# A rebuilt order of work in the token-routing stage, with the low halves of the expert weights subtracted on GpSimd

### What is the reference?

```python
nx = _ln(xk.reshape(-1, 640), ln_pre_g, ln_pre_b)
shared = _swiglu(nx, shared_w12, shared_w3)
probs = softmax(nx @ router_w.T + router_b)
w, idx = top_k(probs, 2); w = w / sum(w)
combine = sum(one_hot(idx, 8) * w[..., None], axis=1)
hid = einsum('td,efd->tef', nx, experts_w12)
gate, val = split(hid, 2)
eo = einsum('teh,eoh->teo', silu(gate) * val, experts_w3)
out = _ln(shared + einsum('teo,te->to', eo, combine), ln_post_g, ln_post_b)
```

### Which lines change?

In the route stage the weights come as one array, in 18 halves of 896 columns, loaded into two buffers by DMAs that ScalarE issues; the low halves are subtracted on GpSimd, between its groups of scatters, and no longer on VectorE. The down product, the logits of a token tile, the softmax and the choice of experts trail the batch by a step, the slots by up to two; groups are now two, two, two, one and one batches. The inverse root of the layer norm is Exp(-0.5 Ln(v + eps)) on ScalarE with a Newton step of three operations, in place of Sqrt, a reciprocal and four more. The table of blocks is computed at the end of the route stage, and the rows of the tokens after the first two splits of the expert stage. The shared rows of batches 0 and 1 of the key/value stage are loaded in the expert stage; in the key/value stage the weights are split earlier, and batch 1 is summed after the split of batch 0.

The diff, cut to its core:

```diff
+def newton(link, dve, ve, rs, tmp):
+
+    link(dve.scalar_tensor_tensor(out=tmp, in0=rs, scalar=-0.5, in1=rs, op0=ALU.mult, op1=ALU.mult))
+    link(dve.tensor_tensor(tmp, tmp, ve, ALU.mult))
+    link(dve.scalar_tensor_tensor(out=rs, in0=tmp, scalar=1.5, in1=rs, op0=ALU.add, op1=ALU.mult))
...
+
+    NB, XR, RW = 2, 3, 2
+    GROUPS = ((0, 1), (2, 3), (4, 5), (6, ), (7, ))
+    GROUP_OF = {u: q for q, us in enumerate(GROUPS) for u in us}
+    NPIECES = 2 * (E + 1)
+    HALF = (KT1 * 256 + D) // 2
...
-        raw = sb("raw", [P, 1792])
-        xn = sb("xn", [TP, XR, BT, K1])
+        raw = sb("raw", [P, RW, HALF])
+        xns = [sb(f"xn{z}", [TP, BT, K1]) for z in range(XR - 1)] + [xn_last]
...
+        def parts(i):
+
+            c, slot = ORDER[i // 2], i % RW
+            f_hi, f_lo = (w[:, c].rearrange("p k n -> p (k n)") for w in (w1_hi, w1_lo))
+            if i % 2 == 0:
+                return [(f_hi[:, 0:HALF], f_lo[:, 0:HALF], raw[:, slot, :])]
+            left = KT1 * 256 - HALF
+            return [(f_hi[:, HALF:], f_lo[:, HALF:], raw[:, slot, 0:left]), (w2_hi[:, c], w2_lo[:, c], raw[:, slot, left:])]
+
+        def through(i):
+
+            return 3 * (i // 2) + 1 + 2 * (i % 2)
...
-            def weights(i):
-                if i:
-                    sp.wait_ge(wlo_done, 2 * i)
-                c = ORDER[i]
-                sp.dma_start(raw_w1(i), w1[c].rearrange("(k p) n -> p k n", p=P)).then_inc(w_in, 16)
-                sp.dma_start(raw_w2(i), w2[c]).then_inc(w_in, 16)
-
...
+            def split_w(i):
+                for z, (hi, lo, src) in enumerate(parts(i)):
+                    pool.wait_ge(whi_done, through(i) - len(parts(i)) + z + 1)
+                    nc.gpsimd.tensor_tensor(lo, src, hi.bitcast(F32), ALU.subtract).then_inc(wlo_done, 1)
+
+            def scatter(q):
                 pool.wait_ge(slots_done, q + 1)
                 if q:
                     pool.wait_ge(summed, q)
                 nc.gpsimd.tensor_tensor(small[:, 0:1], small[:, 1:2], small[:, 1:2], ALU.add).then_inc(summed, 1)
                 for r in range(2):
-                    for t in range(q * PAIR, (q + 1) * PAIR):
+                    for t in range(*tiles_of(q).indices(NT)):
                         pool.indirect_dma_start(ids_d, bass.IndirectOffsetOnAxis(ap=slots[:, r, t:t + 1], axis=0),
                                                 idw[:, r, t, :], None).then_inc(ids_out, 16)
+
+            split_w(0)
+            split_w(1)
+            for b in range(B):
+                split_w(2 * b + 2)
+                split_w(2 * b + 3)
+                for q in ended(b - 2):
+                    scatter(q)
+            for q in range(GROUP_OF[B - 2], len(GROUPS)):
+                scatter(q)
...
+            for b in range(B - 1):
+                transposes(b + 1, 0)
+                transposes(b + 1, 1)
+                if b:
+                    token_logits(b - 1)
+                else:
+                    pe.wait_ge(wlo_done, through(1))
                 shared_half(b, 0)
...
+                transposes(b + 1, 2)
+                if b:
+                    down(b - 1)
+                transposes(b + 1, 3)
+                for q in ended(b - 2):
+                    ranks(q)
+                shared_half(b, 1)
+                transposes(b + 1, 4)
                 router_logits(b)
-                if nxt:
-                    transposes(b + 1, 3)
-                shared_half(b, 1)
-                if nxt:
-                    transposes(b + 1, 4)
-                token_logits(b)
-                down(b)
-            ranks(B // 2 - 1)
-            pe.wait_ge(rank_done, B // 2)
+            b = B - 1
...
-                a.activation(rs[:], ve[:], ACT.Sqrt).then_inc(sqrt_done, 1)
+                a.preload_act_table_set("natural_log_exp_and_others")
+                a.activation(rs[:], mv[:, :, 1], ACT.Ln, bias=eps[:, 0:1]).then_inc(ln_done, 1)
+                act.wait_ge(ln_done, u + 1)
+                a.activation(rs[:], rs[:], ACT.Exp, scale=-0.5).then_inc(root_done, 1)
...
+            def load_w(i):
+                if i >= RW:
+                    act.wait_ge(wlo_done, through(i - RW))
+                at = slice(i % 2 * HALF, (i % 2 + 1) * HALF)
+                act.dma_start(raw[:, i % RW, :], w[ORDER[i // 2], :, at]).then_inc(w_in[i % RW], 16)
+
             def split_w(i):
-                act.wait_ge(w_in, 32 * (i + 1))
-                a.activation(w1_hi[:, ORDER[i]], raw_w1(i), ACT.Copy).then_inc(whi_done, 1)
-                a.activation(w2_hi[:, ORDER[i]], raw_w2(i), ACT.Copy).then_inc(whi_done, 1)
+                act.wait_ge(w_in[i % RW], 16 * (i // RW + 1))
+                for hi, lo, src in parts(i):
+                    a.activation(hi, src, ACT.Copy).then_inc(whi_done, 1)
+                if RW <= i + 1 < NPIECES:
+                    load_w(i + 1)
...
+            load_w(0)
+            load_w(1)
+            act.wait_ge(eps_set, 1)
             root(0)
...
             a.activation(r_hi[:], r_raw[:], ACT.Copy).then_inc(rhi_done, 1)
+            root(1)
             split_w(0)
-            root(1)
-            for b in range(B):
-                nxt = b + 1 < B
-                if nxt:
-                    split_x(b + 1, 0)
-                    split_x(b + 1, 1)
-                    split_x(b + 1, 2)
-                copy_logits(b)
-                if nxt:
-                    split_x(b + 1, 3)
-                gate(b)
-                if nxt:
-                    split_x(b + 1, 4)
-                hidden(b)
+            split_w(1)
+            for b in range(B - 1):
+                split_x(b + 1, 0)
+                split_x(b + 1, 1)
+                split_x(b + 1, 2)
+                if b:
+                    keep(b - 1)
+                split_x(b + 1, 3)
+                split_w(2 * b + 2)
                 if b + 2 < B:
                     root(b + 2)
-                if b % 2:
-                    act.wait_ge(mx_done, b // 2 + 1)
-                    a.activation(pr[:], key[:], ACT.Exp).then_inc(ex_done, 1)
-                keep(b)
-                split_w(b + 1)
+                for q in ended(b - 1):
+                    softmax(q)
+                gate(b)
+                split_x(b + 1, 4)
+                hidden(b)
+                split_w(2 * b + 3)
+                copy_logits(b)
+            b = B - 1
+            softmax(GROUP_OF[b - 1])
+            copy_logits(b)
+            keep(b - 1)
+            split_w(2 * b + 2)
+            gate(b)
+            softmax(GROUP_OF[b])
+            hidden(b)
+            split_w(2 * b + 3)
+            keep(b)
             act.wait_ge(acc_out, 16 * B)
...
-            def split_w(i):
-                c = ORDER[i]
-                dve.wait_ge(whi_done, 2 * i + 1)
-                v.tensor_tensor(w1_lo[:, c], raw_w1(i), w1_hi[:, c].bitcast(F32), ALU.subtract).then_inc(wlo_done, 1)
-                dve.wait_ge(whi_done, 2 * i + 2)
-                v.tensor_tensor(w2_lo[:, c], raw_w2(i), w2_hi[:, c].bitcast(F32), ALU.subtract).then_inc(wlo_done, 1)
...
+            for b in range(B - 1):
+                ahead = b + 2 < B
+                split_x(b + 1, 0)
+                if ahead:
+                    statistics(b + 2, 0)
+                for q in ended(b - 2):
+                    choose(q, 1)
+                    count(q)
+                    weights(q)
+                split_x(b + 1, 1)
+                if ahead:
+                    statistics(b + 2, 1)
+                for q in ended(b - 1):
+                    softmax(q)
+                split_x(b + 1, 2)
+                if ahead:
+                    statistics(b + 2, 2)
+                    variance(b + 2)
+                split_x(b + 1, 3)
+                if ahead:
                     normalise(b + 2)
-                if b % 2:
-                    choose(b // 2)
-                split_w(b + 1)
-            find_slots(B // 2 - 1)
+                for q in ended(b - 2):
+                    find_slots(q)
+                hidden(b)
+                split_x(b + 1, 4)
+                split_h(b)
+                for q in ended(b - 1):
+                    choose(q, 0)
+            b = B - 1
+            two, one, nil = GROUP_OF[b - 2], GROUP_OF[b - 1], GROUP_OF[b]
+            choose(two, 1)
+            count(two)
+            weights(two)
+            softmax(one)
+            find_slots(two)
+            choose(one, 0)
+            choose(one, 1)
+            count(one)
+            hidden(b)
+            weights(one)
+            softmax(nil)
+            find_slots(one)
+            split_h(b)
+            choose(nil, 0)
+            choose(nil, 1)
+            count(nil)
+            weights(nil)
+            find_slots(nil)
             dve.wait_ge(count_full, 1)
-            v.tensor_copy(routes["count"][:], rank[:, 0:E])
+            top(v.tensor_copy(routes["count"][:], rank[:, 0:E]))
+            dve.wait_ge(wlo_done, through(NPIECES - 1))
```

(272 more changed lines are left out.)

162 lines of the change are left out of this document (60 added, 102 removed).

### What does the profiler show before the change?

One profiled execution on the slowest core, in us unless ns is written; L12 is line 12 of the kernel. 1 busy time (PEld: TensorE's weight loads), 2 busy tenths in 40 slices (PEclk: granted clock), 3 DMA queues, 4 the chain that ended last, 5 costly groups with the idle time before them and its releaser, 6 DMA issues. The chain is left out here.

```text
span 2373.4 us, 34839 instructions
## 1 busy us (share of the span) xinstructions
PE 2004.8 (84%) x12066; PEld 1796.4 (76%) x12066; DVE 1256.7 (53%) x2841; ACT 983.9 (41%) x1843; POOL 388.0 (16%) x454
## 2 busy tenths in 40 slices
PE   4655499609996999999999999739599999977998
PEld 3544399506775989898899899638499999976997
DVE  4545355358882664554655645424466666633533
ACT  4544366314552543333434333212366666642111
POOL 0223433222200000110100101110211212211520
PEclk9777699859998999999999999859799999988999
DMA  4443366454643331322303211141567767647641
GB/s 143 136 127 104 89 182 182 148 154 132 203 144 128 99 125 46 75 60 67 68 34 81 75 47 40 38 131 62 197 228 246 239 228 249 228 152 195 192 155 34
DMA packets 152134, 312.27 MB, mean 132 GB/s; under 512 B 36951, under 2 KB 51447, under 8 KB 152001
## 3 DMA queue, kind: packets, MB, share of 16 engines
q1 hardware_dynamic: 108392, 226.76, 29.1%
q0 software_dynamic: 35040, 59.24, 9.8%
q10 hardware_dynamic: 8568, 24.50, 3.2%
HBM read 210.63 MB, written 99.62 MB: 131 GB/s over the span
## 5 line engine op out<-in xcount | busy, mean ns | idle before, releaser
L77 PE MATMUL ex_gu<-ex_x_hi,ex_w_hi 128*128 128x256 f32 x744 | 210.7, 283 | 3.8 <-issue 3.8
L1681 ACT ACTIVATE q_ex<-q_qp,q_minus 128x376 f32<-128x376 f32 x128 | 73.4, 573 | 333.8 <-PE q_qp L79 333.8
L79 PE MATMUL ex_gu<-ex_x_hi,ex_w_lo 128*128 128x256 f32 x744 | 210.6, 283 | 0.0
L78 PE MATMUL ex_gu<-ex_x_lo,ex_w_hi 128*128 128x256 f32 x744 | 209.9, 282 | 0.0
L1754 DVE SCALAR_TENSOR_TENSOR q_sq<-q_qp,q_more,q_ex 128x376 f32<-128x376 f32 x128 | 77.8, 608 | 244.2 <-ACT q_ex L1684 243.7
L77 PE MATMUL q_qp<-q_x_hi,q_wq_hi 128*128 128x376 f32 x512 | 172.5, 337 | 18.7 <-DMA q_kv_lo<-kv_lo 18.2
L78 PE MATMUL q_qp<-q_x_lo,q_wq_hi 128*128 128x376 f32 x512 | 172.3, 337 | 0.0
L79 PE MATMUL q_qp<-q_x_hi,q_wq_lo 128*128 128x376 f32 x512 | 172.1, 336 | 0.0
L77 PE MATMUL q_wp<-q_wo_hi,q_a_hi 128*125 128x512 f32 x384 | 163.6, 426 | 0.0
L78 PE MATMUL q_wp<-q_wo_lo,q_a_hi 128*125 128x512 f32 x384 | 153.6, 400 | 0.0
L79 PE MATMUL q_wp<-q_wo_hi,q_a_lo 128*125 128x512 f32 x384 | 152.9, 398 | 0.0
(11 more groups left out here) (402 smaller groups left out, 5926.0 us busy)
## 6 DMA issues: line engine op xcount, KB each, us to landing
ex_w_raw<-ffn_w SPq DMA_DIRECT2D x31, 1408.0 KB
ex_w_raw<-ffn_w SPq DMA_DIRECT2D x31, 512.0 KB
y<-ex_y ACTq DMA_DIRECT2D x31, 512.0 KB
tok_y<-te_y SPq DMA_DIRECT2D x27, 512.0 KB, 5.1
tr_xn<-x SPq DMA_DIRECT2D x8, 937.5 KB
tok_xn<-tr_xn SPq DMA_DIRECT2D x8, 937.5 KB
xT_hi<-kv_x_hi SPq DMA_DIRECT2D x8, 752.0 KB
xT_lo<-kv_x_lo SPq DMA_DIRECT2D x8, 752.0 KB
```

The source lines that it names most:

```text
L77: eng.matmul(out, w_hi, x_hi, start=first, stop=False)
L78: eng.matmul(out, w_hi, x_lo, start=False, stop=False)
L79: return eng.matmul(out, w_lo, x_hi, start=False, stop=last)
L1681: a.activation(ex[:, z, :], qp[:, z, 0:BN], ACT.Relu, bias=minus[:, h:h + 1], scale=-1.0).then_inc(neg_done, 1)
```

### What were the times without the change?

| | |
|---|---|
| median of 3 runs | 2373.6 us (2372.28 to 2375.35) |
| the profiled execution's own time | 2375.04 us |
| its span | 2373.4 us |
| mean granted TensorE clock | 0.918 |
| busy share of the span: PE, DVE, ACT, POOL | 84%, 53%, 41%, 16% |

### What did the forecast say?

The prediction took the route stage to be bound by handovers between compute engines, none of them full. Its terms, 42 - 8 - 8 + 6 + 14 = 46 us saved, gave 2328 us, range 2303 to 2354.

### Faster or slower?

Run time stayed within half a per cent, up by 0.41%.

| | us | |
|---|---|---|
| before, median of 7 runs beside the changed kernel | 2373.6 | 2372.18 to 2380.07 |
| changed kernel, median of 7 runs | 2384.24 | 2379.02 to 2390.78 |
| ratio | 1.0041 | 95% interval 1.0027 to 1.0055 |
| profiled execution of the changed kernel: own time, span | 2382.1, 2380.4 | clock 0.919 |

A forecast was written before the change was run, and what follows sets the result against it.

The forecast's parts named there:

- a chain of handovers between compute engines: Route stage: engines hold 13 to 16 us of a 24 us step; about 18 us expected, seven steps saving about 42 us.
- The premise that no engine was full: Route stage, 100 to 150 us: DVE busy 26.2, ACT 25.8 and PE 32.5 of 50 us.
- strongest other side: Route stage: GpSimd's in-order queue holds every weight buffer; steps stay 24 us, tail grows 25, end near 2380; no separate chance.
- the last 24 scatters queue behind the last subtraction: End of route stage: 24 scatters (37 us) wait behind the last subtraction, against 12 before; costs 8 us.
- The block table moved under the scatters: End of route stage: the unit table, 252.6 to 258.7 us, moves under the scatters, saving 6 us.
- The key/value stage's first feature: Key/value stage: the 10.3 us wait for shared rows goes, second batch's sums come later; first feature 14 us sooner.
- GpSimd's subtractions took 4.5 us a step: Route stage: subtractions add, as bounds, 2 to 6 us a step to GpSimd's 9 us of scatters.
- The stall of ScalarE behind GpSimd's bursts: Route stage: bursts of 12 scatters (19 us) free a weight buffer late, so ACT stalls; costs 8 us.

### Why was the prediction wrong?

**The main cause.** The reordered route stage saved nothing in its steps because they were limited by DMA: the loads and stores of 125 partitions run on 5 of the 16 DMA engines. In the changed kernel, while compute stood idle from 72 to 84 us, the DMA share was 0.32 (5.1 of 16) at 129 GB/s; a step moves 2.69 MB this way, by an estimate at 130 GB/s 20.7 us of 25.1; what fills the other 4 us no run shows. With these transfers cut into pieces of 112 and 13 partitions, nothing else changed, the share rose to 0.99 at 265 GB/s (68 to 76 us), a step fell to 19.9 us, and the time from 2384.2 to 2340.0 us. Cut at 115 and 10, as many pieces but no gain in engines for the large one, it stayed at 2380.3. The Trainium skill, "DMA: Bandwidth & Descriptors", section "Why a DMA increments its semaphore by 16 and not by 1", says that a transfer is dealt to the largest number of engines, at most 16, that divides the slowest dimension on both sides. By that 125 gives 5, 112 gives 16 and 115 gives 5; the traces and the times agree.

**The step that failed.** The prediction said that a step of 24 us was a chain of handovers between compute engines that hold 13 to 16 us of work, so that a better order would bring 18 us, and 42 us over seven steps. The premise that no engine was full left out the DMA engines, whose mean share was 0.44 in 100 to 150 us. That mean hides the same plateau: in 15 of its 25 stretches of 2 us the share was 0.31 to 0.37, and in two it was 0.97 and over. Measured: seven steps took 170.9 us before and 175.9 after, a loss of 5 where 42 were to be won. The kernel before was under the same limit: with the cut alone it took 2347.6 us in place of 2375.8, and its steps 21.2 in place of 24.4 us. Nor was the order worth 42 us once the limit was gone: with the cut in both kernels seven steps took 148.4 us in the old order and 139.5 in the new, 9 us less, and the whole 2347.6 and 2340.0 us. With the cut and the subtractions left on VectorE, the new order took 134.7 and 2327.0 us.

The prediction's strongest other side came near the measured 2384 us in its number, by luck. It had GpSimd's queue hold every weight buffer, steps of 24 us, a tail 25 us longer and an end near 2380 us. But with the subtractions back on VectorE alone a step still took 24.9 us, so GpSimd's queue did not set the steps, and the tail grew by 16 us.

**Where the wait went.** VectorE's 34.9 us of waiting in its weight split, which the change removed, was in the main ScalarE's wait for the load of the weights (31.4 us), handed on: with the cut alone in the kernel before, it fell to 9.7 us. With two buffers and issue from ScalarE the wait for the load was still there, 51.2 us on ScalarE; with the cut in the changed kernel it was 0. That the load, which has 128 partitions, is held up only in its part on the busy 5 engines is argued: no row names the engine of a packet.

**Why slower, not the same.** The tail. The forecast had the mechanism right, that the last 24 scatters queue behind the last subtraction in GpSimd's order, but charged 8 us; the end of the stage came 16 us later against the last batch. The slots of the first 12 of them lay ready at 224.9 us, the scatters began at 237.1 and took 38 us. With the subtractions on VectorE they began at 220.7, and the time fell by 13 us, to 2371.0, no longer slower than before (2375.8 beside it); from the last batch's Silu to the last scatter it was 36.1 us, against 47.0 with GpSimd's subtractions and 31.2 before.

The shared expert's Silu of the first batch also came 6.3 us later, for which the prediction had no term. With the subtractions on VectorE it came at 48.1 us instead of 51.2, so GpSimd's part costs 3 of these 6 us. It was not only that GpSimd is slower (40.2 us for all 27 subtractions, against 20.2 on VectorE): VectorE was slower beside it. Its normalisation of three token tiles and the small subtraction behind it, for which the transposes waited, in the changed kernel (with GpSimd's row) and then with the subtractions on VectorE:

```profile
33.54 4.09 DVE L590 TENSOR_SCALAR tr_xn<-tr_xn,tr_mv,tr_rs 125x640 f32<-125x640 f32 x3
37.55 1.25 DVE L675 TENSOR_TENSOR tr_r_lo<-tr_r_raw,tr_r_hi 128x40 fp32r<-128x40 f32 x1
33.85 4.90 POOL L323 TENSOR_TENSOR tk_w_lo<-tr_raw,tk_w_hi 128x896 fp32r<-128x896 f32 x3 [28.48 <-ACT tk_w_hi L482]
...
33.66 1.66 DVE L578 TENSOR_SCALAR tr_xn<-tr_xn,tr_mv,tr_rs 125x640 f32<-125x640 f32 x3
35.24 0.19 DVE L668 TENSOR_TENSOR tr_r_lo<-tr_r_raw,tr_r_hi 128x40 fp32r<-128x40 f32 x1
```

The transposes behind them began at 39.0 us, and at 35.6 with the subtractions on VectorE. What makes the other 3 us stays open.

**What was right.** The block table moved under the scatters: the distance from the last scatter to the first low half of the expert stage shrank by 5.1 us (forecast 6). The key/value stage's first feature came 14.1 us sooner after the last expert output (forecast 14), and about all of it held to the end. GpSimd's subtractions took 4.5 us a step, inside the forecast's bounds of 2 to 6. The stall of ScalarE behind GpSimd's bursts (forecast 8 us) did not show while the loads were slower still; with the transfers cut it was there, 9.3 us in two waits. That the changed kernel with the transfers cut ended at 2340.0 us, inside the forecast's range, does not bear the forecast out: 28 us come from the same cut in the kernel before, and 8 us from the change.

### What carries over to other kernels?

When a stage's engines are all half idle, look at the DMA share of a stretch in which they all wait, not of the whole stage: here a plateau at a third (0.32) was transfers on 5 of 16 engines, and it limited like a full one. Choose the partitions of a transfer, or cut it, so that the bulk divides by 16 (here 112 + 13 for 125: 28 us in the one order of work, 44 us in the other). Before moving work to an in-order queue that also ends the stage, add up what stands in that queue after the last input, and look at what the engine beside it does meanwhile (here VectorE's normalisation, 4.1 us in place of 1.7).

### What did the hardware show unexpectedly?

Transfers of 125 partitions with rows of 2560 bytes held a DMA share of 0.32 and 129 GB/s while compute stood idle, some 26 GB/s for each of 5 engines. In pieces of 112 and 13 partitions such rows moved at 265 GB/s in a stretch with a share of 0.99, only some 17 GB/s for each of 16: the rate doubled where the engines in use tripled, and why is open. GpSimd's subtraction of 128x896 float32 took 2.1 us, and all 27 subtractions took twice VectorE's time (40.2 against 20.2 us). While GpSimd subtracted, VectorE's three normalisations of 125x640 float32 took 4.09 us, and 1.66 us with GpSimd idle; the runs show that VectorE is slower beside GpSimd there, not how.
